# Last layer norm taken tile by tile: one variance, one power and one normalization for each of four tiles

### What does this kernel compute?

```python
def _layernorm(x, axis=-1, eps=1e-05):
    m = jnp.mean(x, axis=axis, keepdims=True)
    v = jnp.var(x, axis=axis, keepdims=True)
    return (x - m) / jnp.sqrt(v + eps)

def _L0_attn_ref(x, W_lat, b_lat, W_d, b_d, W_proj, b_proj):
    # 16 heads; k = x @ W_lat + b_lat serves as keys and values of all heads
    q = (x @ W_d + b_d).reshape(Bx, Tx, NH, L)
    ...
    att = jax.nn.softmax(att, axis=-1)          # causal
    ...
    return y @ W_proj + b_proj

def _L0_ffn_ref(hidden_states, router_weight, router_bias, w1, b1, w2, b2):
    # the top half of the tokens by router score, 256 of 512
    ...
    h = jax.nn.gelu(jnp.einsum('bkd,df->bkf', selected, w1) + b1)
    processed = jnp.einsum('bkf,fd->bkd', h, w2) + b2
    weighted = processed * weights[:, :, None]
    ...
    out = flat.at[flat_idx].add(weighted.reshape(b * K, d))
    return out.reshape(b, s, d)

x = _layernorm(x + _L0_attn_ref(x, ...), axis=-1)
x = _layernorm(x + _L0_ffn_ref(x, ...), axis=-1)
```

### Which lines change?

Each of the four tiles gets a variance, a power and a normalization of its own. VectorE takes the variance of tile 0 before it adds up tile 3, that of tile 1 behind the fourth add-up, then minus the mean of all four, the variance of tile 2, the normalization of tile 0, the variance of tile 3, and the normalizations of tiles 1 to 3. GpSimd does four powers of one column in place of two powers of two columns. The stores stay as they were.

```diff
--- before.py
+++ after.py
@@ -169,7 +169,8 @@
             sems(n) for n in ("hid_ready", "gelu_done", "hid_hi_done", "hid_split"))
         net_ready, net_hi_done, net_split = (
             sems(n) for n in ("net_ready", "net_hi_done", "net_split"))
-        minus_mean_done, squares_done = sem("minus_mean_done"), sem("squares_done")
+        minus_mean_done, squares_done, last_var_done = (
+            sem(n) for n in ("minus_mean_done", "squares_done", "last_var_done"))
         scattered, sum_done, stored = sems("scattered"), sems("sum_done"), sems("stored")
 
         def wait(eng, s, value):
@@ -1171,24 +1172,31 @@
             net_low(1, 0)
             layernorm_apply(0, 1, range(TILES))
             net_low(1, 1)
-            for j in range(TILES):
+            def last_variance(tiles):
+                t = slice(tiles[0], tiles[-1] + 1)
+                dve.wait_ge(squares_done, tiles[-1] + 1)
+                dve.tensor_scalar(ve[:, 2 * BATCH - 1, t], squares[:, t], 1.0 / DIM ** 3, EPS,
+                                  ALU.mult, ALU.add).then_inc(last_var_done, 1)
+
+            def last_apply(j):
+                z = x1[:, TILES + j, :]
+                dve.wait_ge(rstd_done[1], 2 + j + 1)
+                dve.tensor_scalar(z, z, minus_mean[:, j:j + 1], rstd[:, 2 * BATCH - 1, j:j + 1],
+                                  ALU.add, ALU.mult).then_inc(ln_done[1], 1)
+
+            for j in range(TILES - 1):
                 add_up(1, j)
-            for half in range(2):
-                t = slice(2 * half, 2 * half + 2)
-                dve.wait_ge(squares_done, 2 * half + 2)
-                dve.tensor_scalar(ve[:, 2 * BATCH - 1, t], squares[:, t], 1.0 / DIM ** 3, EPS,
-                                  ALU.mult, ALU.add).then_inc(var_done[1], 1)
-                if half == 0:
-                    dve.wait_ge(sum_done[1], TILES)
-                    dve.tensor_scalar(minus_mean[:, :], z_sum[:, :], -1.0 / DIM, None,
-                                      ALU.mult).then_inc(minus_mean_done, 1)
+            last_variance((0,))
+            add_up(1, TILES - 1)
+            last_variance((1,))
+            dve.wait_ge(sum_done[1], TILES)
+            dve.tensor_scalar(minus_mean[:, :], z_sum[:, :], -1.0 / DIM, None, ALU.mult).then_inc(minus_mean_done, 1)
+            last_variance((2,))
             dve.wait_ge(minus_mean_done, 1)
-            for half in range(2):
-                dve.wait_ge(rstd_done[1], 2 + half + 1)
-                for j in range(2 * half, 2 * half + 2):
-                    z = x1[:, TILES + j, :]
-                    dve.tensor_scalar(z, z, minus_mean[:, j:j + 1], rstd[:, 2 * BATCH - 1, j:j + 1],
-                                      ALU.add, ALU.mult).then_inc(ln_done[1], 1)
+            last_apply(0)
+            last_variance((3,))
+            for j in range(1, TILES):
+                last_apply(j)
 
         @block.gpsimd
         def _(pool):
@@ -1300,9 +1308,12 @@
                 hidden_low(f)
             for half in range(2):
                 x1_low(1, half)
-            for b in range(BATCH):
-                for half in range(2):
-                    inverse_deviation(b, 1, half)
+            for half in range(2):
+                inverse_deviation(0, 1, half)
+            for j in range(TILES):
+                pool.wait_ge(last_var_done, j + 1)
+                pool.tensor_tensor(rstd[:, 2 * BATCH - 1, j:j + 1], ve[:, 2 * BATCH - 1, j:j + 1],
+                                   minus_half[:, j:j + 1], ALU.pow).then_inc(rstd_done[1], 1)
     return nc
 
 
```

### What did one profiled run look like?

The page is one execution under the profiler, slowest core; times in us unless marked ns, Lnnn a source line. Parts: engine busy times, 40 slices in busy tenths (PEclk is TensorE's granted clock), DMA queues, the critical chain, the costliest instruction groups (busy, mean ns, idle before and its releaser), DMA issues.

```text
span 296.5 us, 6302 instructions
## 1 busy us (share of the span) xinstructions
PE 286.2 (97%) x1942; PEld 260.9 (88%) x1942; DVE 223.2 (75%) x697; ACT 211.9 (71%) x582; POOL 144.1 (49%) x202
## 2 busy tenths in 40 slices
PE   6999999999999999999999999999999999999991
PEld 3887999999999999999999999999999999999991
DVE  2688777777777777777888788988778877498684
ACT  3588777777777777777777777777788777763632
POOL 3647533333333348655555755556556512184011
PEclk9999999999999999999999999999999999999998
DMA  6492111111111111111011111111110000000003
GB/s 188 115 308 67 45 32 36 34 33 35 35 35 35 35 36 33 40 35 39 32 28 36 32 37 35 36 38 35 39 36 20 19 21 0 2 1 0 2 21 121
DMA packets 17738, 13.42 MB, mean 45 GB/s; under 512 B 1433, under 2 KB 17458, under 8 KB 17714
## 3 DMA queue, kind: packets, MB, share of 16 engines
q1 hardware_dynamic: 17714, 13.13, 14.9%
HBM read 12.07 MB, written 1.05 MB: 44 GB/s over the span
## 4 chain that ended last, share of the span: by engine, by line
PE 88%; DVE 6%; ACT 2%; issue 1%; SPq 1%; DMA 1%; POOLq 0%; DVEq 0%; ACTq 0%
PE bank L363 17%; PE bank L365 17%; PE bank L364 16%; PE bank L462 11%; PE ps_out L363 6%; PE ps_out L365 6%; PE ps_out L364 6%; PE bank L512 2%; PE bank L442 2%; DMA bias_rows<-in_L_ffn_b 1%; DVE x L1047 1%; ACT squared L833 1%; PE bank L551 1%; DVE sel L1055 1%; PE bank L553 1%
## 5 line engine op out<-in xcount | busy, mean ns | idle before, releaser
L720 ACT ACTIVATE probs<-probs,negmax 128x512 f32<-128x512 f32 (+3 forms) x128 | 72.6, 575 | 7.0 <-DVE negmax L886 5.6
L1201 POOL TENSOR_TENSOR wd_hi<-wd_raw,zero 128x256 fp32r<-128x256 f32 x32 | 24.7, 772 | 94.0 <-DVE probs L943 88.4
L727 ACT CAST pT_hi<-bank 128x512 fp32r<-128x512 f32 (+2 forms) x96 | 43.5, 488 | 33.0 <-PE bank L462 33.0
L893 DVE TENSOR_TENSOR pT_lo<-bank,pT_hi 128x512 fp32r<-128x512 f32 (+2 forms) x96 | 53.0, 553 | 10.7 <-ACT pT_hi L727 10.6
L886 DVE CUSTOM_DVE_ANT_0 probs<-bank,mask_row 128x512 f32<-128x512 f32 (+3 forms) x128 | 59.2, 482 | 0.6 <-PE bank L365 0.6
L462 PE MATMUL bank<-ident,probs 128*128 128x128 f32 x320 | 45.3, 272 | 0.0
L462 PEld LDWEIGHTS bank<-ident,probs 128*128 128x128 f32 x320 | 38.5, 140 | 5.3 <-issue 0.2
L363 PE MATMUL ps_out<-wp_hi,yT_hi 128*128 128x256 f32 x128 | 38.6, 301 | 0.1
L363 PE MATMUL bank<-kT_hi,qT_hi 128*128 128x512 f32 (+2 forms) x96 | 37.7, 393 | 0.2 <-DVE qT_lo L840 0.2
L903 DVE TENSOR_TENSOR yT_lo<-bank,yT_hi 128x512 fp32r<-128x512 f32 x32 | 22.1, 691 | 19.0 <-PE bank L365 12.7
L365 PE MATMUL ps_out<-wp_hi,yT_lo 128*128 128x256 f32 x128 | 36.2, 283 | 0.0
(11 more groups left out here) (149 smaller groups left out, 741.8 us busy)
## 6 DMA issues: line engine op xcount, KB each, us to landing
wd_raw<-in_L_attn_W_d SPq DMA_DIRECT2D x32, 128.0 KB, 2.2
wp_raw<-in_L_attn_W_proj SPq DMA_DIRECT2D x32, 128.0 KB, 2.1
wf_raw<-in_L_ffn_w SPq DMA_DIRECT2D x2, 1024.0 KB, 7.2
x_nat<-in_L_attn_x SPq DMA_DIRECT2D x4, 256.0 KB, 3.3
out<-x SPq DMA_DIRECT2D x3, 256.0 KB, 2.2
out<-x SPq DMA_DIRECT2D x2, 128.0 KB, 1.9
wlat_raw<-in_L_attn_W_lat SPq DMA_DIRECT2D x1, 128.0 KB, 3.7
bproj_all<-in_L_attn_b_proj SPq DMA_DIRECT2D x1, 128.0 KB, 3.5
```

Of the source, the lines that this page charges most:

```text
L720: act.activation(p_tile(s, j), p_tile(s, j), ACT.Exp, bias=negmax[:, s, j:j + 1], scale=-1.0, accum_out=sums[:, s, j:j + 1]).then_inc(exp_ ...
L727: act.copy(pT_hi[:, turns[n][3]], turns[n][2]).then_inc(pt_hi_done, 1)
L893: dve.tensor_tensor(pT_lo[:, dst], src, pT_hi[:, dst].bitcast(F32), ALU.subtract).then_inc(pt_lo_done, 1)
L1201: pool.tensor_tensor(hi, src, nothing, ALU.add).then_inc(hi_done, 1)
```

### How long did it take before?

| | |
|---|---|
| time, median of 3 | 297.97 us (297.77 to 298.22) |
| profiled execution | 298.18 us, span 296.5 us |
| TensorE busy, granted clock | 286.2 us, 0.997 |
| VectorE busy | 223.2 us |
| ScalarE busy | 211.9 us |
| GpSimd busy | 144.1 us |
| one store of 128 KB, issue to landing | 1.9 us |
| one store of 256 KB, issue to landing | 2.2 us |

### Faster or slower?

The kernel needs nearly the same time, 0.17% less.

The changed kernel takes 297.62 us (median of 17 runs, 297.21 to 297.94), the kernel before 298.05 us (median of 17 runs, 297.61 to 298.23). The ratio is 0.9983, with a 95% interval of 0.9977 to 0.999: 0.43 us faster, a small gain and a clear one. The forecast was 298.1 us, a little slower.

What follows compares the result with a forecast made beforehand. The end was taken to be bound by a relay of variance, power, normalizations and store, with GpSimd becoming its queue: plus 0.57, minus 0.32, so plus 0.25 us, likeliest 298.1 us, range 297.4 to 298.7.

Steps and rivals of the forecast that it cites:

- What bounds the end: Tail after the last scatter: variance 292.18, power to 293.26, two normalizations to 294.03, then the store; nothing hides behind TensorE.
- The fourth sum of squares: ScalarE in the tail: comes when it came before, so its variance stays at about 292.2.
- Four in a row at 0.69 end at 293.83, 0.57 us later: GpSimd's four powers from 291.07, each 0.69 us, end 0.57 us later than the 293.26 of before.
- the normalization saved: VectorE, behind the last power: one normalization instead of two, 0.32 us less on the path.
- the fixed cost that was weighed at two thirds: GpSimd's powers: most of the 0.69 to 0.77 us is a cost of each call; chance two thirds.
- the 0.35 us of a cost by columns alone: GpSimd's powers: 0.35 us for one column, no queue forms, about 0.5 us less, 297.4; no separate chance given.
- the prediction's own sum: The tail: plus 0.57 us for four powers, minus 0.32 us for one normalization, so plus 0.25 us.
- GpSimd as the queue of the tail: Four powers instead of two make GpSimd the queue of the tail, ending 0.57 us later than before.
- The slower one: GpSimd's four powers at 0.77 us, 0.1 us between them, end at 294.55; kernel at 298.9 us; no separate chance given.

### Why the forecast of a small loss met a small gain

**What bounds the end: right for the kernel before.** The prediction put the old end on the last pair's variance, its power, two normalizations and the store. With the normalization of tile 2 held back until the last power was done, so that two stood behind that power again, the last normalization ended 0.25 us later (4.33 against 4.08 us from the start of the first add-up) and the kernel took 297.88 us against 297.62; one normalization was expected to be worth 0.32 us, and the last power gave 0.07 back. The time by itself does not settle it: the ratio to the kernel before was 0.9989 (0.9977 to 1.0001), and that of the change is 0.9983. The fourth sum of squares stayed where it was, 2.60 us from the start of the first add-up (2.61 before), as the prediction had it.

**The step that failed: "Four in a row at 0.69 end at 293.83, 0.57 us later".** This was the row of four powers, each at the price of a power of two columns, and the term was mis-sized. A power of one column takes 0.55 us and one starts every 0.5 us in a row; the four took 2.19 us where 2.76 were counted. With the normalization saved, this term turned a gain into a forecast loss. A trial of one to four columns gave 0.56, 0.70, 0.85 and 1.00 us: about 0.41 us for each call and 0.15 us for each column, neither the fixed cost that was weighed at two thirds nor the 0.35 us of a cost by columns alone. With 2.19 us in the prediction's own sum the row ends at 291.07 + 2.19 = 293.26, exactly where the last power ended before, and what is left is the normalization, 0.32 us: 297.65 us against the 297.62 measured. That it comes so close is partly luck. The first power began 1.45 us from the start of the first add-up, not 1.53, since it followed the start of its one-column variance by 0.23 us and not by 0.31; and the kernel before takes 298.05 us in the longer series, not 297.97. The prediction reasoned from one shape to another with a single point; the nearest row it had, 0.47 us for 128 plain columns, said nothing on what a power costs per column.

**GpSimd as the queue of the tail: right in kind.** The prediction said that four powers in place of two would make GpSimd what the end waits for. The chain of waits after the change goes through the powers without a gap. With the first variance taken behind the fourth add-up again, the first power started 0.41 us later, the last normalization ended 0.30 us later, and the kernel took 297.96 us, which gives back 0.34 of the 0.43 us. So both parts are needed for the whole gain: the early first variance keeps four calls from ending late, and the tile-by-tile order leaves one normalization behind the last. Splitting the last pair alone, with three powers, showed no gain in the time: 298.0 us with the last variance behind a normalization (ratio 1.0002, 0.9993 to 1.0011), 298.03 us with it ahead (0.9999, 0.9983 to 1.0015, an interval that leaves a gain open). In their traces the last normalization ended at 4.35 and 4.27 us, between the 4.49 of the kernel before and the 4.08 of the changed one.

**The main cause, outright.** The last power of the changed tail ends 0.09 us earlier than before (3.63 against 3.72 us from the start of the first add-up) and has one normalization behind it instead of two, 0.32 us. That is 0.41 of the 0.43 us by which the kernel is faster; the normalization, put back by itself, took back 0.26 us, and the late start of the powers, by itself, 0.34 us. The two overlap, so they are not to be added. The last store, which no longer stands behind the one ahead of it, is issued another 0.07 us closer to its normalization; what became of that by the end can't be read from spans given to 0.1 us.

**The two other outcomes it named.** The slower one was that each power of the four keeps 0.77 us with 0.1 us between them, for 298.9 us. By its own terms, with three gaps between four powers, the row ends at 294.45 and not at 294.55, and the time is 298.8. The 0.77 us of the kernel before was a power of two columns beside VectorE's normalizations, where powers of two columns with none beside them take 0.69 to 0.70, so it was not the price of the next power in a row. A price by columns alone, 0.35 us for one, was to keep the queue from forming, at 297.4 us; the queue formed.

**The range** of 297.4 to 298.7 us held 297.62; the chance of 0.71 for a change within 0.2% went to the right place, but the direction was the wrong one.

### What carries over to other kernels?

Before a batch of small operations is split, price the operation at two sizes: here 0.56 us for one column and 0.70 us for two decided between a loss and a gain, and one point could not. A finer split pays in a tail where it takes work off the end of the last wait, and only if its first piece also starts early enough that the extra calls are done by then. When the gain of a step in the tail doesn't come (here with one of the four powers left out: 297.56 us against 297.62), look at what the other engines do beside it before the queue itself.

### What did the runs show of the hardware that I had not expected?

A normalization on VectorE (128 x 256 float32, SBUF to SBUF, with two scalars per partition) can hold up a power on GpSimd beside which it runs. In the changed kernel the third and fourth power ended 0.03 and 0.04 us behind a normalization and took 0.67 and 0.62 us; with no normalization beside them, powers of one column took 0.55 to 0.56 us. With one of four powers left out, the one of tile 2 took 0.77 us and nothing was won; with the normalization of tile 1 left out too it took 0.68 us, and with that of tile 0 left out as well 0.55 us, and the last normalization ended at 4.07, 4.00 and 3.92 us from the start of the first add-up. Two powers of the trial of widths show the same beside other tensor-scalar operations of VectorE: one of one column took 0.76 us and ended 0.04 us behind such an operation, one of three columns took 0.92 us instead of 0.85 and ended 0.03 us behind. In the changed tail it costs little: with no normalization beside its end the last power ended 0.07 us sooner (3.56 against 3.63).

Not every normalization does it. One that lies wholly within a power cost it nothing: one from 292.20 to 292.61 beside a power from 292.18 left it at 0.54 us. And the second power of the changed kernel, 291.23 to 291.78, ended at its 0.55 us in the middle of a normalization that began 0.27 us after it and took 0.43 us, against 0.41 for most. The exact moments at which a power is open to this are not settled; one of 0.75 us with three normalizations beside it ended 0.04 us behind the last of them.

The Trainium skill, in "SBUF — State Buffer", "Who interferes with whom", says that VectorE and GpSimd share a pair of SBUF ports as an exclusive lock, and lists `tensor_scalar` among the operations that can take it when their operands meet certain conditions. The traces agree that the two get in each other's way, with the 0.55 us of a power grown to as much as 0.77. They differ on the extent: by that section the one that issues first has the pair for its whole instruction and the other fully blocks, but normalizations that began after a power had begun took their 0.40 to 0.43 us all the same, and it was the power, first to start, that ended later.

Where one store waits for another on SyncE, they are issued 0.39 to 0.51 us apart. Before the change the last store was issued 0.10 us behind its normalization, since the one ahead was still being issued; after it, 0.03 us. Where the first of the three stores was held back until the second was ready too, three were issued in a row, and the last went out 0.41 us behind its normalization.
